# Ones behind the values written one stage earlier; queries and keys turned and copied ahead of the next inputs

## The edit

On VectorE the two memsets of ones stand at the start of the third stage instead of the fourth. In each round of the fourth stage TensorE turns the queries and keys of r + 1 ahead of the inputs of r + 2, and ScalarE copies them in that order. The waits of each piece move with it. In round -1 the third stage's last-group contraction `contract(2)` now follows both.

```diff
@@ p3_vector
+            v.memset(vv[:, :, :, HD:HD + 1], 1.0)
+            v.memset(vv_b[:, :, :, HD:HD + 1], 1.0).then_inc(s("r_ones"), 1)
             turned(0)
@@ p4_tensor, body
                     last.then_inc(s("r_nt"), 1)
+                if has(r + 1):
+                    at_least(pe, "r_rope", (r + 1) * 2 + 2)
+                    at_least(pe, "r_x", r - 1)
+                    for j in range(4):
+                        last = pe.transpose(TURN4[:, j * T:(j + 1) * T], turned4[:, j * 128:(j + 1) * 128], ident[0:T, 0:T])
+                    last.then_inc(s("r_kt"), 1)
                 if has(r + 2):
                     at_least(pe, "r_xs", r + 3)
                     if has(r + 1):
...
                     last.then_inc(s("r_xtr"), 1)
                 if isinstance(r, int) and r == -1:
                     contract(2)
-                if has(r + 1):
-                    at_least(pe, "r_rope", (r + 1) * 2 + 2)
-                    at_least(pe, "r_x", r - 1)
-                    for j in range(4):
-                        last = pe.transpose(TURN4[:, j * T:(j + 1) * T], turned4[:, j * 128:(j + 1) * 128], ident[0:T, 0:T])
-                    last.then_inc(s("r_kt"), 1)
@@ p4_scalar, body
-                if has(r + 2):
-                    act.wait_ge(s("r_xtr"), r + 3)
-                    act.activation(xnT[:, :, 0:T], MIX4[:, KD * T:2 * KD * T].rearrange("p (k t) -> p k t", k=KD),
-                                   ACT.Copy).then_inc(s("r_xnT"), 1)
                 if has(r + 1):
                     act.wait_ge(s("r_kt"), r + 2)
...
                     last.then_inc(s("r_kt_out"), 1)
+                if has(r + 2):
+                    act.wait_ge(s("r_xtr"), r + 3)
+                    act.activation(xnT[:, :, 0:T], MIX4[:, KD * T:2 * KD * T].rearrange("p (k t) -> p k t", k=KD),
+                                   ACT.Copy).then_inc(s("r_xnT"), 1)
@@ p4_vector
-            v.memset(vv[:, :, :, HD:HD + 1], 1.0)
-            v.memset(vv_b[:, :, :, HD:HD + 1], 1.0).then_inc(s("r_ones"), 1)
             v.wait_ge(s("r_ones"), 1)
```

## What the kernel has to compute

```python
x = x + _L0_ffn_ref(_layernorm(x), ...)                # third stage
x = x + _L1_attn_ref(_layernorm(x), qkv_w, out_w)      # fourth stage
x = x + _L1_xattn_ref(_layernorm(x), ctx, W_q, W_kv)   # fifth stage

def _L1_attn_ref(x, qkv_w, out_w):                     # 16 heads of 16 features
    q, k, v = split_heads(x @ qkv_w.T)
    q = q * cos + rotate_half(q) * sin                 # the same for k
    scores = where(block_mask, q @ k.T * scale, lowest)
    return merge_heads(softmax(scores) @ v) @ out_w.T
```

## Baseline

| what | value |
|---|---|
| device time, median of 3 | 1156.93 us |
| profiled execution: its own time | 1156.52 us |
| profiled execution: span of the trace | 1154.6 us |
| TensorE busy | 1073.7 us (93%) |
| VectorE busy | 694.5 us (60%) |
| ScalarE busy | 568.9 us (49%) |
| GpSimd busy | 437.4 us (38%) |
| mean granted TensorE clock | 0.984 |

### Its profile

How to read it: one execution, slowest core, us unless ns; L and a number is a source line. 1 busy time by engine, 2 the same in 40 slices (tenths; PEclk the granted TensorE clock), 3 DMA queues, 4 the chain that set the end, 5 groups by cost and what they waited for, 6 DMA issues and landing times.

```text
span 1154.6 us, 30297 instructions
## 1 busy us (share of the span) xinstructions
PE 1073.7 (93%) x12212; PEld 761.9 (66%) x12212; DVE 694.5 (60%) x1707; ACT 568.9 (49%) x1020; POOL 437.4 (38%) x362
## 2 busy tenths in 40 slices
PE   4999999999999999799979999989999999789997
PEld 2656777777777777566656666666666666556664
DVE  5465656666666665247636666634555555658885
ACT  2454566556665565432314555546666666522221
POOL 5479999999999990111000000001111111000000
PEclk8999999999999999899999999999999999999998
DMA  7412212122122100300000000001000002000000
GB/s 200 141 69 92 88 52 87 63 86 86 52 83 86 63 0 2 111 8 1 1 1 2 2 0 0 1 15 29 27 27 27 27 27 69 9 1 1 24 14 28
DMA packets 25968, 49.04 MB, mean 42 GB/s; under 512 B 8775, under 2 KB 17668, under 8 KB 23348
## 3 DMA queue, kind: packets, MB, share of 16 engines
q1 hardware_dynamic: 22868, 27.02, 7.7%
q0 software_dynamic: 3040, 21.17, 5.0%
HBM read 44.51 MB, written 1.84 MB: 40 GB/s over the span
## 4 chain that ended last, share of the span: by engine, by line
PE 78%; DVE 14%; ACT 5%; issue 2%; DMA 1%; SPq 0%; POOL 0%; ACTq 0%; POOLq 0%; DVEq 0%
PE PS L573 8%; PE PS L566 5%; PE PO L590 5%; PE PS L1426 4%; PE PT L604 4%; PE PO L1443 4%; PE PS L935 3%; PE PO L941 3%; PE PT L1464 3%; PE PT L622 3%; PE PO L1483 2%; PE PT L1174 2%; PE PO L1477 2%; DVE prob L802 2%; PE PS L1712 2%
## 5 line engine op out<-in xcount | busy, mean ns | idle before, releaser
L802 DVE TENSOR_REDUCE prob<-PS 112x2 f32<-112x224 f32 (+1 forms) x256 | 158.4, 661 | 101.9 <-PE PS L573 94.6
L726 ACT ACTIVATE big<-PS 125x896 f32<-125x896 f32 x128 | 117.7, 920 | 117.9 <-PE PS L573 117.9
L566 PE MATMUL PS<-big,qm 32*112 32x487 f32 x512 | 137.3, 611 | 10.8 <-DVE prob L802 6.7
L573 PE MATMUL PS<-qm,big 32*125 32x112 f32 (+1 forms) x2048 | 140.9, 276 | 0.4 <-issue 0.4
L573 PEld LDWEIGHTS PS<-qm,big 32*125 32x125 f32 (+1 forms) x2048 | 118.3, 180 | 1.8 <-issue 1.7
L229 POOL TENSOR_TENSOR tick_g<-tick_g 1x1 f32<-1x1 f32 x36 | 6.8, 190 | 286.1 <-PE PO L1231 157.8
L1617 POOL TENSOR_TENSOR qm<-qT,pmask 128x224 f32<-128x224 f32 x32 | 17.9, 559 | 223.6 <-DVE qT L1310 223.6
L1545 ACT ACTIVATE big<-PS 125x1792 f32<-125x1792 f32 x48 | 79.6, 1658 | 31.2 <-PE PS L1426 31.2
L566 PEld LDWEIGHTS PS<-big,qm 32*112 32x112 f32 x512 | 35.5, 169 | 49.8 <-issue 33.5
L1846 POOL TENSOR_TENSOR m_raw<-f_up,f_down 128x1024 f32<-128x1024 f32 x20 | 59.2, 3000 | 6.0 <-DVE PO L324 6.0
L1846 POOL TENSOR_TENSOR m_raw<-m_raw,f_coef 128x1024 f32<-128x1024 f32 x20 | 60.0, 2998 | 0.0
(11 more groups left out here) (320 smaller groups left out, 2514.8 us busy)
## 6 DMA issues: line engine op xcount, KB each, us to landing
ctxT<-in_ctx SPq DMA_DIRECT2D x32, 375.0 KB, 3.0
f_down<-in_L_ffn_up_weights POOLq DMA_DIRECT2D x5, 1024.0 KB, 5.0
f_coef<-in_L_ffn_up_weights POOLq DMA_DIRECT2D x5, 1024.0 KB, 5.1
f_down<-in_L_ffn_down_weights POOLq DMA_DIRECT2D x5, 1024.0 KB, 4.9
f_coef<-in_L_ffn_down_weights POOLq DMA_DIRECT2D x5, 1024.0 KB, 5.0
f_up<-in_L_ffn_W_exp SPq DMA_DIRECT2D x1, 1024.0 KB, 6.9
f_turned<-in_L_ffn_W_con SPq DMA_DIRECT2D x1, 1024.0 KB, 5.2
X<-in_x SPq DMA_DIRECT2D x2, 448.0 KB, 4.5
```

Of the source, the lines that this page charges most:

```text
L566: last = pe.matmul(PS[0:T, g, 0:T + TC], q[rows, m, e, :], k[rows, m, e, :], start=True, stop=True)
L573: last = pe.matmul(PS[0:n, g, t * T:(t + 1) * T], ko[rows, m, e, lo:lo + n], qo[rows, m, e, :], start=True, stop=True)
L726: act.activation(prob2[:, e, g:g + 2, :, :].rearrange("p r c q -> p r (c q)"), PS[0:KT, g:g + 2, 0:NB2 * T], ACT.Exp).then_inc(s("x_probs" ...
L802: last = v.tensor_reduce(nm2[:, m, e, g:g + 2, 16 * (1 - e) + part], PS[0:T, g:g + 2, lo:hi], AX.X, ALU.max, negate=True)
```

## A guess before measuring

TensorE, nearly always busy in the fourth stage, waits once each round for ScalarE's copies. Saving 6.5 to 7 us over 14 rounds, perhaps half a microsecond in round -1 and nothing from the memsets gave 1150 us, range 1147 to 1154 us.

## Timing with the edit

The edit saved 1.3% of the run time.

The changed kernel took 1143.65 us, the median of 4 runs (1141.63 to 1144.82), against 1156.01 us for the kernel before, the median of 4 runs in the same comparison: a ratio of 0.9872 with a 95% interval of 0.9842 to 0.9902. The gain is 12.4 us, where 6 to 7 us were forecast. The profiled execution's span is 1141.5 us, 13.1 us shorter.

A forecast was written before the change was run, and what follows sets the result against it.

The forecast's parts named there:

- round -1: Fourth stage, round -1: hiding the copies behind the contraction was to give perhaps half a microsecond.
- the memsets are worth nothing: Memsets of ones on VectorE: moving them gains nothing; 0.11 us for the one read, with no engine seen waiting.
- the rounds: Fourth stage, 14 rounds: first query copy starts 0.5 us earlier, gaining 0.45 to 0.5 us each, 6.5 to 7 us.
- TensorE's wait of 0.17 us for the copied values: Fourth-stage rounds: the turned inputs wait 0.17 us on TensorE for the values' copy, one reason the key copies start late.
- TensorE's own work would fill the former gap: Before line 1149 in each round: TensorE's work fills the 0.54 us idle time, 7.2 us in 15 rounds.
- The feared loss: Next queries' and keys' projection waits for the late input copy: 0.36 us in 14 rounds, 5 us added; slower 0.03.

## Review

### Why the prediction was right and wrong

The fourth-stage stretch is the time from the third stage's last expansion matmul to the fifth stage's first query matmul in its loop; in the traces it went from 197.7 to 184.2 us. The direction was right, with a gain of 12.4 us by medians (1156.01 to 1143.65 us) and 13.5 us in the traces' fourth stage; the forecast of 1150 us, with 1147 to 1154 us as its range, was too small a gain.

- **What failed: "the memsets are worth nothing".** This step went by the 0.11 us of one memset and by a listing of the profile that named no engine waiting for it. What moved with them was the moment of their semaphore, and TensorE waited for it at the fourth stage's door (its first instructions), ahead of work that does not need the ones. Before, VectorE reached the memsets only behind its quantizing of weights for a later stage, at 583.33 us, and TensorE stood idle for 4.17 us; with the memsets early it stood for 0.77 us. Its first contraction then took 3.68 us in place of 5.37 us. With the memsets' move alone the fourth-stage stretch shortened by 5.1 us, and with the memsets left behind the quantizing and only TensorE's wait moved to the first use of the ones by 5.0 us. So TensorE's wait is the cause of these 5 us, not the memsets' work. The profile labels this idle time "issue" and names no releaser. The Trainium skill, "Perfetto Trace Analysis", section "Optimization Strategy", says to look for each gap of the engine that bounds the stretch and to identify the semaphore it waits on. The trace agrees: the gap was there to be seen, next to the memsets.
- **What was not thought of: the clock behind the idle time.** The granted clock was 0.68 in the mean over the first contraction before, a mix of its two levels of 1.2 and 2.4 GHz, and 1.00 after. With extra matmuls in the idle time the contraction ran at 1.00 and took 3.62 us. So 1.7 of the 5.1 us are the price of matmuls behind an idle engine here. The Trainium skill, "TensorE: Matmul & The Clock Gate", section "What's actually happening", says that the default state is throttled and activity releases it. Here the clock read 0.50 from 585 to 587 us, in the contraction behind 4.17 us of idle time, and 1.00 from 588 us on, with TensorE busy since 583.76 us.
- **What was right: the rounds.** The forecast was 0.45 to 0.5 us in each of 14 rounds, 6.5 to 7 us. The rounds behind round -1 (the last one ahead of the first scores) gave 7.3 us. Most of it came as forecast: ScalarE's first query copy starts 0.57 us earlier in the round that was read, and over these rounds TensorE's wait for the copies fell by 5.0 us, from 7.4 to 2.4 us. The forecast named TensorE's wait of 0.17 us for the copied values only as a reason for the late copies; this wait is gone too, and that is the other 2.2 us. The forecast said that TensorE's own work would fill the former gap; it nearly does, with 0.22 us left in one round. The wait for the copies shrinks only with both engines: with TensorE's order changed alone it was 8.1 us, with ScalarE's alone 7.3 us.
- **What was mis-sized: round -1.** Half a microsecond was forecast where the copies hide behind the third stage's last contraction; 1.1 us came, and the same 1.1 us with TensorE's order changed alone.
- **The feared loss did not come.** The projection was to wait for the late input copy. The four transposes ahead of it hide the copy in all but one of the rounds: the projection's waits for it sum to 0.5 us. With ScalarE's order changed alone they sum to 3.0 us, so the fear had a ground in rounds that lack those transposes.

The sum by the traces is 5.1 (door, with the faster contraction) + 1.1 (round -1) + 7.3 (rounds) = 13.5 us. The rounds' 7.3 us, waits that are gone, are the largest part of the gain and came about as forecast. The main cause of the miss is the door of the stage: 5.1 us, which the forecast set to zero.

### What to carry to other kernels

A small instruction is priced by who waits for its semaphore and by what stands ahead of it in its queue, not by its own duration: look at the idle time of the bounding engine right around it, also where the profile says only "issue" and names no waiter. Put a wait where the data is first used, since an engine that runs in order holds back everything behind the wait. When two engines hand work on through queues, a new priority pays in full only if both queues keep it: here 8.4 us with both, 2.7 us with TensorE's alone, and a loss of 2.3 us with ScalarE's alone, each in the stretch and beyond what the memsets gave.

### What the runs showed of the hardware

Idle time on TensorE was followed by a lower granted clock: 4.17 us of idle time, then 0.68 in the mean and 5.37 us for work that takes 3.68 us; 2.08 us of idle time, then 0.53 and 3.57 us for work that takes 1.88 us. Yet 1.73 us ahead of the same four matmuls in the kernel before was followed by 1.00 (601.8 to 603.8 us), and they took 1.97 us: here 0.35 us more of idle time went with 1.6 us more of matmul time, so the price of a wait was not in proportion to its length. In f32 each of the eight extra matmuls of 128x448 left two records and took 6.25 / 8 = 0.78 us.
